# Second attention: a ring of three pairs of score banks, values two steps behind, one value bank, turn and tail in later slots

**Profiler page.** One profiled execution on the slowest core, in us unless ns is written; L12 is line 12 of the kernel. 1 busy time (PEld: TensorE's weight loads), 2 busy tenths in 40 slices (PEclk: granted clock), 3 DMA queues, 4 the chain that ended last, 5 costly groups with the idle time before them and its releaser, 6 DMA issues.

```text
span 2206.2 us, 45682 instructions
## 1 busy us (share of the span) xinstructions
PE 2073.0 (94%) x10800; PEld 1467.0 (66%) x10800; DVE 1683.5 (76%) x3458; ACT 1198.0 (54%) x1873; POOL 925.4 (42%) x904
## 2 busy tenths in 40 slices
PE   2999998999999899999999999999899899999999
PEld 2777776666666677777777777763333237777777
DVE  3777777777777577777588888876777777888887
ACT  3666664555555566666444444445555554444444
POOL 1655554323332456666444444440211214444444
PEclk9999998999999999999999999998889799999999
DMA  4333334233332234434211111123223201111112
GB/s 159 108 101 111 107 105 125 79 100 100 86 86 76 79 116 113 119 116 118 76 44 44 43 43 47 46 90 99 93 76 107 83 30 39 44 43 43 43 42 74
DMA packets 119983, 179.36 MB, mean 81 GB/s; under 512 B 33408, under 2 KB 37856, under 8 KB 119776
## 3 DMA queue, kind: packets, MB, share of 16 engines
q1 hardware_dynamic: 119904, 178.41, 27.0%
HBM read 147.15 MB, written 31.20 MB: 81 GB/s over the span
## 4 chain that ended last, share of the span: by engine, by line
PE 60%; issue 14%; POOL 11%; DVE 10%; ACT 2%; DMA 1%; SPq 1%; DVEq 1%; POOLq 1%; ACTq 0%
PE pair L382 12%; PE pair L384 11%; PE pair L383 11%; POOL h_lo L1282 9%; PE pair L763 4%; PE bank L598 3%; PE pair L598 3%; PE pair L683 3%; PE bank L584 3%; PE pair L705 3%; PE bank L382 1%; DVE rmax L1112 1%; PE bank L384 1%; PE bank L383 1%; DVE h_hi L1055 1%
## 5 line engine op out<-in xcount | busy, mean ns | idle before, releaser
L1288 POOL TENSOR_TENSOR h_lo<-hid,h_hi 128x512 fp32r<-128x512 f32 x256 | 333.7, 1303 | 441.5 <-ACT h_hi L852 441.4
L382 PE MATMUL pair<-xnT_hi,w_hi 128*128 (+1 forms) x1056 | 432.9, 410 | 1.1 <-DVE prod L1035 1.1
L1282 POOL TENSOR_TENSOR h_lo<-hid,h_hi 128x512 fp32r<-128x512 f32 x256 | 329.9, 1292 | 225.5 <-ACT h_hi L820 224.3
L384 PE MATMUL pair<-xnT_hi,w_lo 128*128 (+1 forms) x1056 | 418.4, 396 | 0.0
L383 PE MATMUL pair<-xnT_lo,w_hi 128*128 (+1 forms) x1056 | 416.2, 394 | 0.0
L847 ACT ACTIVATE hid<-pair,bias 128x512 f32<-128x512 f32 x256 | 176.3, 689 | 326.8 <-PE pair L384 323.0
L382 PE MATMUL pair<-h_hi,w_hi 128*128 128x512 f32 x784 | 318.3, 406 | 18.4 <-POOL h_lo L1282 8.9
L384 PE MATMUL pair<-h_hi,w_lo 128*128 128x512 f32 x784 | 309.5, 395 | 0.0
L383 PE MATMUL pair<-h_lo,w_hi 128*128 128x512 f32 x784 | 308.5, 394 | 0.0
L1055 DVE TENSOR_SCALAR h_hi<-pair,nb 128x512 fp32r<-128x512 f32 x256 | 191.1, 747 | 84.2 <-PE pair L384 83.2
L1035 DVE SCALAR_TENSOR_TENSOR prod<-pair,bias,wb 128x512 f32<-128x512 f32 x256 | 191.0, 746 | 67.0 <-PE pair L384 56.1
(11 more groups left out here) (174 smaller groups left out, 3355.1 us busy)
## 6 DMA issues: line engine op xcount, KB each, us to landing
wb<-parts_dram SPq DMA_DIRECT2D x512, 128.0 KB, 2.9
wb<-parts_dram SPq DMA_DIRECT2D x128, 256.0 KB, 3.3
parts_dram<-attn_parts SPq DMA_DIRECT2D x96, 256.0 KB, 3.0
attn_q_st<-parts_dram SPq DMA_DIRECT2D x64, 256.0 KB, 2.7
k_one<-parts_dram SPq DMA_DIRECT2D x128, 64.0 KB, 2.4
attn_k_st<-parts_dram SPq DMA_DIRECT2D x32, 256.0 KB, 3.0
stage_w<-in_w_dram SPq DMA_DIRECT2D x32, 130.0 KB, 2.5
stage_w<-in_w_dram SPq DMA_DIRECT2D x6, 512.0 KB, 9.1
```

The costliest lines, as they stand in the source:

```text
L382: eng.matmul(o, w_hi_, v_hi, start=start, stop=False, **kw)
L384: return eng.matmul(o, w_lo_, v_hi, start=False, stop=stop, **kw)
L1282: eng.tensor_tensor(h_lo[:, p % NH0, :], hid[:, unit_of(p) % NHID, :] if p else hs[:, :], h_hi[:, p % NH0, :].bitcast(F32), ALU.subtract). ...
L1288: eng.tensor_tensor(h_lo[:, j % NH1, :], hid[:, j // 2 % NHID, :], h_hi[:, j % NH1, :].bitcast(F32), ALU.subtract).then_inc(lo1p_ready, 1)
```

**Timings so far.**

- time, median of 3 runs: 2202.41 us (2200.76 to 2204.6)
- profiled execution, its own time: 2207.97 us
- its span: 2206.2 us
- mean granted TensorE clock: 0.969
- busy: TensorE, VectorE, ScalarE, GpSimd: 2073.0, 1683.5, 1198.0, 925.4 us
- attn1: first scores to last: 1484.0 to 1808.6 us

**Task.**

```python
def kernel_func(q, k):
    scores = jnp.einsum('bhqd,bhkd->bhqk', q, k) / jnp.sqrt(jnp.asarray(HD, q.dtype))
    w = jax.nn.relu(scores)
    return w / (jnp.sum(w, axis=-1, keepdims=True) + KERN_EPS)
qkv = (x @ w_qkv).reshape(Bx, Sx, H, 3 * HD)
q, k, v = jnp.split(qkv, 3, axis=-1)
attn = kernel_func(q, k)
out = jnp.einsum('bhqk,bhkd->bhqd', attn, v)
out = out @ w_out + b_out
y = x + out
return (y - mu) * jax.lax.rsqrt(var + LN_EPS) * gamma + beta
```

**Patch.** Scores now go to three pairs of banks (0 to 5) in a ring: a pair is two heads of a slot, so slot n makes pairs 2n and 2n+1, and pair m waits for the ReLU of pair m-3. One instruction takes the ReLU of a whole pair: the even pairs go to ScalarE, the odd ones to VectorE, but in slots 0, 2, 10, 11 and 13 ScalarE takes both. The `probs` ring has four buffers. The values of a slot are multiplied two or three slots later, by a table, with none in slots 2 and 10; the last three value groups of a chunk run in slots 0 and 1 of the next. All values go to bank 6, so the first group of each half waits until VectorE has turned the half before. The out-projection goes to bank 7, and the tail and the preparation of the next chunk move to later slots. The residual's buffer leaves the attention's memory for that of the experts, and the first loads of expert weights behind attn1 (`wb`) wait for all of its values.

```diff
@@ -77,8 +77,8 @@
                          (16, "act", "aT_hi"), (17, "dve", "aT_lo"), (18, "pe", "proj"), (19, "dve", "res")),
     ("ffn0", "attn0"): ((0, "pe", "pv_2"), (0, "dve", "half"), (0, "dve", "fin"),
                         (7, "act", "aT_hi"), (7, "dve", "aT_lo"), (8, "pe", "proj"), (9, "dve", "res")),
-    ("attn1", "attn1"): ((0, "pe", "pv_last"), (1, "dve", "half"), (2, "dve", "fin"), (3, "act", "aT_hi"),
-                         (4, "dve", "aT_lo"), (6, "pe", "proj"), (7, "dve", "y_norm"), (8, "pool", "y_rstd"), (9, "dve", "y_scale"), (10, "pool", "y_add")),
+    ("attn1", "attn1"): ((2, "dve", "half"), (3, "dve", "fin"), (4, "act", "aT_hi"), (5, "dve", "aT_lo"), (10, "pe", "proj"),
+                         (11, "dve", "y_norm"), (12, "pool", "y_rstd"), (13, "dve", "y_scale"), (14, "pool", "y_add")),
     ("ffn1", "attn1"): ((0, "pe", "pv_last"), (0, "dve", "half"), (0, "dve", "fin"), (3, "act", "aT_hi"),
                         (3, "dve", "aT_lo"), (5, "pe", "proj"), (7, "dve", "y_norm"), (8, "pool", "y_rstd"), (10, "dve", "y_scale"), (11, "pool", "y_add")),
 }
...
@@ -92,13 +92,13 @@
     "ffn0 after attn0": ((4, 4, 5, 8, 8, 10, 10, 11), (12, 12, 13, 13, 13, 14, 14, 14, 15, 16, 16)),
     "attn0": ((0, 0, 0, 1, 1, 2, 2, 3), (5, 5, 6, 6, 7, 7, 7, 8, 9, 11, 11)),
     "ffn1": ((4, 5, 6, 8, 9, 12, 12, 14), (16, 16, 18, 18, 19, 20, 21, 23, 24, 27, 27)),
-    "attn1": ((0, 0, 1, 2, 2, 3, 3, 3), (8, 8, 9, 9, 10, 10, 10, 11, 12, 13, 13)),
+    "attn1": ((0, 0, 0, 1, 1, 3, 3, 4), (6, 6, 7, 7, 8, 8, 9, 9, 12, 14, 14)),
 }
 QKV_AT = {
     "ffn0": (None, 11, 11, 11, 12, 12, 12, 13, 14),
     "attn0": (None, 4, 4, 5, 6, 6, 7, 8, 8),
     "ffn1": (14, 17, 17, 18, 19, 19, 20, 21, 21),
-    "attn1": (11, 4, 4, 4, 5, 5, 5, 7, 7),
+    "attn1": (15, 6, 6, 6, 7, 7, 7, 8, 8),
 }
 FIRST_PUT = {"ffn0": 16, "ffn1": 25}
 
...
@@ -107,16 +107,17 @@
 HEADS_AT = (5, 7)
 PC = 32
 NROW = 3
-PRING = 3
+PRING = 4
 NS1 = NQ * NT
 NF = 5
 NS0 = NQ * NF
 AHEAD = 8
 NPAIR = 3
-HEAD_ORDER = (0, 2, 1, 3)
-ACT_THIRD = (0, 2, 4, 6, 8, 10)
-HALF_AT = {"attn0": 13, "attn1": 9}
-PUT_AT = {"attn0": (11, 13, 18, 3), "attn1": (9, 10, 13, 1)}
+NP1 = 2 * NS1
+PV_AT = ((-3,), (-2, -1), (), (0, 1), (2,), (3,), (4,), (5,), (6,), (7,), (), (8,), (9,), (10,), (11,), (12,))
+ACT_BOTH = (0, 2, 10, 11, 13)
+HALF_AT = {"attn0": 13, "attn1": 10}
+PUT_AT = {"attn0": (11, 13, 18, 3), "attn1": (9, 10, 15, 2)}
 Q_FILLS = ((0, ((3, 0),)), (1, ((3, 0),)), (0, ((2, 0), (0, 384))), (1, ((2, 0), (0, 384))), (None, ((1, 0),)))
 K_FILLS = ((0, ((0, 0),)), (1, ((0, 0),)), (0, ((1, P), (3, 0))), (1, ((1, P), (3, 0))), (None, ((2, 0),)))
 LOAD = 1024
...
-
-def act_heads(n):
-
-    return (0, 1, 3) if n in ACT_THIRD else (0, 1)
+
+
+def taken_by(m):
+
+    return "act" if m % 2 == 0 or m // 2 in ACT_BOTH else "dve"
+
+
+def taken(m, who):
+
+    return sum(taken_by(i) == who for i in range(m))
 
 
 def build(nc, x_in, w0, w1, wa, biases, bd3, rows, consts, out, scratch, mixed):
...
-            gate = sb("gate", [P, S], F32, part)
             wb = sb("wb", [P, NWB, S], F32, part)
-            hs = sb("hs", [P, S], F32, part)
-            stage_w1 = sb("stage_w1", [P, LOAD1], F32, part)
+            with ExitStack() as first_layer:
+                gate = sb("gate", [P, S], F32, first_layer)
+                hs = sb("hs", [P, S], F32, first_layer)
+                stage_w1 = sb("stage_w1", [P, LOAD1], F32, first_layer)
+            attn1_xk = sb("attn1_xk", [P, 2, NT, D], F32, part)
         zed = prod
         with ExitStack() as part:
             probs0 = sb("probs0", [P, NF, 2, S], F32, part)
...
         st_ready, p0_full, p0_masked, pv0_done = map(sem, ("st_ready", "p0_full", "p0_masked", "pv0_done"))
-        s1_ps, p1_ready, pv1_done = sem("s1_ps"), [sem(f"p1_ready{j}") for j in range(QUAD)], sem("pv1_done")
+        s1_ps, pv1_done = sem("s1_ps"), sem("pv1_done")
+        p1_ready = {"act": sem("p1_act_ready"), "dve": sem("p1_dve_ready")}
         o_turned, eps_added, rden_ready, attn_ready = map(sem, ("o_turned", "eps_added", "rden_ready", "attn_ready"))
         aT_ready, aT_hi_ready, aT_lo_ready, o_ps = map(sem, ("aT_ready", "aT_hi_ready", "aT_lo_ready", "o_ps"))
...
@@ -434,10 +441,6 @@
         def xs_of(ch):
             return x[:, bass.ds(ch.c * NT, NT), :]
 
-        def tail_bank(ch):
-
-            return bank[4] if ch.kind == "attn1" and not ch.last else bank7
-
         def gate_bank(k):
 
             return bank[(0, 1, 4)[k % NGATE]]
...
@@ -526,6 +529,8 @@
             if step == "wT":
                 st = top0 if ch.kind == "ffn0" else top1
                 eng.wait_ge(st.sem, ch.g * st.per + st.per)
+                if ch.first and ch.s and STAGES[ch.s - 1] == "attn1":
+                    eng.wait_ge(tail.sem, 13 * (NB - 2) + 1)
                 for t in range(NT):
                     ins = eng.transpose(bank7[0:ne, t * P:(t + 1) * P], wgt[:, t, 0:ne], ident[:, :])
                 ins.then_inc(wT_ps, 1)
...
@@ -586,16 +591,24 @@
                                      stop=(quad % 2 == 1 and kb == 2), skip_group_check=True)
             ins.then_inc(pv0_done, 1)
 
+        def taken_wait(ch, m):
+
+            who, back = taken_by(m % NP1), 0 if m >= 0 else 1
+            return p1_ready[who], ROUND + (ch.g - back) * taken(NP1, who) + taken(m % NP1 + 1, who)
+
         def pv1(eng, ch, n):
 
             quad, kb, i = n // NT, n % NT, ch.g * NS1 + n
             if kb == 0:
                 eng.wait_ge(v_put, NQ * ch.ga + quad + 1)
+            if n == 0 and ch.first:
+                eng.wait_ge(x_done, ONE + ch.s * NB)
             if kb == 0 and quad % 2 == 0:
-                eng.wait_ge(o_turned, 2 * ch.ga - 1 + quad // 2)
+                eng.wait_ge(o_turned, 2 * ch.ga + quad // 2)
+            for h in range(2):
+                eng.wait_ge(*taken_wait(ch, 2 * n + h))
             for j in range(QUAD):
-                eng.wait_ge(p1_ready[j], ROUND + i + 1)
-                ins = eng.matmul(bank[5 + quad // 2][PC * j:PC * (j + 1), :], mem1.v_st[:, kb, quad, j, :],
+                ins = eng.matmul(bank6[PC * j:PC * (j + 1), :], mem1.v_st[:, kb, quad, j, :],
                                  probs[:, n % PRING, j, :], start=(n % 8 == 0), stop=(n % 8 == 7))
             ins.then_inc(pv1_done, 1)
 
@@ -618,13 +631,14 @@
                     ins = eng.transpose(bank6[:, t * P:(t + 1) * P], yT[:, t * P:(t + 1) * P], ident[:, :])
                 ins.then_inc(y_tok, 1)
             if step == "pv_last":
-                pv1(eng, ch, NS1 - 1)
+                for m in PV_AT[0] + PV_AT[1]:
+                    pv1(eng, ch, m + NS1)
             if step == "pv_2":
                 pv0(eng, ch, NQ - 1, 2)
             if step == "proj":
                 eng.wait_ge(aT_lo_ready, ch.ga + 1)
-                if ch.kind == "attn1" and not ch.last:
-                    eng.wait_ge(x_done, ONE + ch.G)
+                if ch.kind == "attn1" and isinstance(ch.c, int) and ch.c == NB - 2:
+                    eng.wait_ge(aff_ready, ch.gf + 1)
                 elif ch.last or ch.causal and isinstance(ch.c, int) and ch.c == NB - 2:
                     eng.wait_ge(wT_ready, ch.gf + 1)
                     eng.wait_ge(x_done, ONE + ch.G)
...
@@ -632,7 +646,7 @@
                     eng.wait_ge(v_ready, ch.ga + 3)
                 for t in range(NT):
                     ts = slice(t * P, (t + 1) * P)
-                    ins = products(eng, tail_bank(ch)[:, ts], mem.aT_hi[:, ts], mem.aT_lo[:, ts],
+                    ins = products(eng, bank7[:, ts], mem.aT_hi[:, ts], mem.aT_lo[:, ts],
                                    wa_hi[:, ch.layer, WO, :], wa_lo[:, ch.layer, WO, :])
                 ins.then_inc(o_ps, 1)
 
...
@@ -757,13 +771,20 @@
                 eng.wait_ge(st_in[quad], stacks_in(ch))
             if n == 0 and ch.first:
                 eng.wait_ge(ze_ready, ROUND + ch.stages_before("ffn1") * NB * E1)
-            for j in HEAD_ORDER:
-                rows_ = slice(PC * j, PC * j + NROW * HD)
-                eng.wait_ge(p1_ready[j], ROUND + i)
-                eng.matmul(bank[j][:, :], mem1.k_st[rows_, quad, kb * P:(kb + 1) * P], mem1.q_st[rows_, quad, :],
-                           start=True, stop=True).then_inc(s1_ps, 1)
-            if n:
-                pv1(eng, ch, n - 1)
+            for h in range(2):
+                m = 2 * n + h
+                if m >= NPAIR or not ch.first:
+                    eng.wait_ge(*taken_wait(ch, m - NPAIR if m >= NPAIR else max(k for k in range(NP1) if k % NPAIR == m) - NP1))
+                for j in range(2):
+                    rows_ = slice(PC * (2 * h + j), PC * (2 * h + j) + NROW * HD)
+                    ins = eng.matmul(pair[m % NPAIR][:, j, :], mem1.k_st[rows_, quad, kb * P:(kb + 1) * P], mem1.q_st[rows_, quad, :],
+                                     start=True, stop=True)
+                ins.then_inc(s1_ps, 1)
+            for m in PV_AT[n]:
+                if m >= 0:
```

(49 more changed lines are left out.)

**Forecast.** TensorE bounds a chunk, partly by lower clock, partly waiting for the previous ReLU. Floor 30 us, plus about 2 low clock, plus 2 to 3 waits: 34.5 us; 6.2 less for each of eight chunks, 50 us: 2152 us, range 2118 to 2185.

**Outcome.** The kernel now needs 2.7% less time.

The kernel after takes 2145.02 us (median of four runs, 2142.44 to 2147.88), the kernel before 2203.51 us on the same chip: a ratio of 0.9733, 95% interval 0.9711 to 0.9754, 59 us less. All of it lies in the stage that was changed. These two answers give the stage from its first scores to its last, first before, then after: length, busy us and number of instructions by engine, granted clock, DMA share, GB/s.

A forecast was written before the change was run, and what follows sets the result against it.

The forecast's parts named there:

- The sum by chunk: Second attention stage: 34.5 us for a chunk instead of some 41, put as 6.2 us for each of eight, 50 us.
- a floor of 30 us of TensorE: TensorE in a chunk at full clock: 24 us for sixteen steps, plus 5.5 us for projections and the turn.
- 2 us for low clock that stays: In a chunk of the second attention: about 2 us for low-clock stretches of TensorE that remain.
- 2 to 3 us of waits: In a chunk of the second attention: 2 to 3 us for in-order waits at the half and the tail.
- The clock: TensorE in the second attention: mean granted clock 0.79 and 0.92; step 2.59 us after a wait; value group 1.94 against 1.06.
- VectorE's relief: VectorE in a chunk: 26 half reads become 11 pair reads, 17 - 14 = 3 us less, needing about 27 us.
- the wait of 2.58 us at a chunk's half: TensorE's wait for VectorE, 2.58 us, cited for waiting on the previous key block's ReLU with one score bank per head.
- The other side: ScalarE's five double-pair steps and VectorE's half-turn stop TensorE as often; drained values, later weights add 1 us/chunk: 2210 us; slower 0.07.

**Why the prediction was right.**

The main cause of the gain is that TensorE no longer waits for the newest ReLU, because its scores run three pairs of banks ahead (the ring) and its values come two or three slots behind (the distance; a chunk of 512 rows goes through 16 slots, and the stage has eight chunks). With fewer waits its clock also stays higher (0.93 against 0.86). Taking the third pair of score banks away again brought back 42 of the 59 us; putting the values one slot behind brought back 18; both together 49. The prediction named this cause, and 2145 us lies in its range of 2118 to 2185 us, 7 us under its likeliest 2152.

- **The sum by chunk.** It forecast 34.5 us for a chunk, down from about 41: a floor of 30 us of TensorE, 2 us for low clock that stays, 2 to 3 us of waits (it wrote the difference as 6.2 us, where 41 less 34.5 is 6.5). The chunk measured 33.0 us (263.7 / 8). If all low-clock time is taken as busy, TensorE's 251.3 us are 29.1 us a chunk at the full clock, plus 2.3 us for 37 us at the lower level, plus 1.6 us idle. These are estimates from the stage's means; by them every term was near, and floor and waits were each put about 1 us too high.
- **What it mis-sized.** It put the saving at 6.2 us a chunk; it was 7.6. By the same sum the chunk before was 31.5 + 5.7 + 3.4 us: 3.4 us were saved on the clock, 1.8 on idle time, and 2.4 on the rest, within time that is counted busy. Its likely place is the score groups, busy 107.4 us in the stage before and 84.8 after, though the clock is a part of that too: where heads start one by one, each behind its own ReLU, TensorE counts as busy meanwhile (a group of three heads took 1.39 us behind the wait at the half, where four take 0.80 us at the lower clock). The prediction read clock and idle time from the profile and gave this third part no price.
- **The clock.** It called the low clock part of the price of a wait. Shown: matmuls that nobody reads, put into TensorE's waits in the kernel before, raised the stage's clock from 0.86 to 0.97 and took 17 us off. Shown too that it isn't all: with the values one slot behind the clock was 0.96, and the kernel still lost 18 us. The Trainium skill, page "TensorE: Matmul & The Clock Gate", Part 1, says that TensorE's throttled clock is the default and that activity releases it. The traces agree as far as they show it: 1.94 us for a value group behind a wait, 1.06 us in steady work.
- **VectorE's relief.** It counted 27 us a chunk for VectorE; the trace has 24.4 (195.35 / 8), as pairs take 1.22 us and not 1.29, and the half turn got shorter. It gave the relief itself no price. Putting 32.7 us of VectorE reads back in the kernel after cost only 9 us, so it is a minor part. (ScalarE's side has no run of its own; it is busy 183 us in the stage, as before with 182.)
- **What it missed.** It took the wait of 2.58 us at a chunk's half for the price of one score bank per head, and the later tail (out-projection and residual norm of the chunk before) for no more than a place for waits. In the kernel before, GpSimd's residual work (scaling the norm of the chunk before and adding it to x) ran beside VectorE's half turn (the turn and division of half of a chunk's values) and stretched two of its instructions by 1.7 us a chunk in the mean, with TensorE waiting behind them. Moving only that work, and the copy of the next residual behind it, from slots 10 and 11 to 14 and 15 of the kernel before took 21 us off; with one bank per head still in place, the wait at the half fell from 2.58 to 1.0 us. That is about a third of the gain, for two numbers in the slot tables. The parts are not to be added: counted from the kernel before, this move brings 21 us and all the rest of the change 38 more; counted from the kernel after, ring and distance carry 49 and all the rest 10. With ring and distance in place, half of the old collision put back (four GpSimd additions beside it) left TensorE's stop at the half as it was in six chunks, 0.88 us; the kernel took 6 us more, and the added idle time lay mostly elsewhere. What a collision of the full size would cost there is not settled.
- **The other side.** It feared that the slots in which ScalarE takes both pairs would stop TensorE as often as before. They do stop it at the half, for 0.88 us in six chunks, where the kernel before stopped for 2.50 to 2.58, and a low-clock stretch follows in four of the six; this is a part of the 12.4 us of idle time that is left, where the kernel before had 27.0. It also feared 1 us a chunk from the values left for the next stage and the later loads of expert weights; they cost nothing: 397.6 us from the last scores to the end in both.

**What to carry to other kernels.**

Where TensorE feeds readers of its banks, count how many reads it may run ahead: one pair of banks more, and consumers two steps behind, were worth 49 us of 2205 here, while VectorE's shorter reads were worth about nine. Before rebuilding a pipeline, look at the instruction that the waiting engine waits behind: if it takes three to five times its usual length in some slots, look for what runs beside it, since a move in a table may cure it. A wait of TensorE costs more than its length when its clock falls behind it.

**What the runs showed of the hardware.**

- **GpSimd beside VectorE.** A TENSOR_SCALAR of 128x32 took 1.00 us instead of 0.19, and a TENSOR_TENSOR of 128x256 took 1.50 us instead of 0.43, while GpSimd ran additions and products of 128x512 with two inputs. A RECIPROCAL of 128x32 kept its 0.35 us and a STREAM_TRANSPOSE of 128x512 its 0.70, also where four GpSimd additions ran right beside them. The Trainium skill, page "SBUF — State Buffer", section "Who interferes with whom", says that VectorE instructions with two SBUF inputs contend with GpSimd's reads, and that `tensor_scalar` can, under conditions on its operands, enter a mode that takes the ports shared with GpSimd. The trace agrees in that both instructions grew; in which mode the first one ran it does not show.
- **Useless matmuls made the kernel faster.** 112 matmuls of 128x512 (31.6 us busy) in TensorE's waits took 17 us off.
